# Gate rows of two expert mixtures: from a product on TensorE to broadcasts by DMA within SBUF

### What does this kernel compute?

```python
# the first mixture (16 experts, hidden size 128)
gate_logits = x @ gate_w + gate_b
topk_vals, topk_idx = jax.lax.top_k(gate_logits, 2)
topk_w = jax.nn.softmax(topk_vals, axis=-1)
h = jax.nn.relu(jnp.einsum('bsh,ehf->bsef', x, w1) + b1)
expert_out = jnp.einsum('bsef,efh->bseh', h, w2) + b2
sel = jnp.take_along_axis(expert_out, topk_idx[:, :, :, None], axis=2)
moe = jnp.sum(topk_w[..., None] * sel, axis=2)
y = x + moe
mixture = (y - mean(y)) / sqrt(var(y) + eps) * gamma + beta
...
# the second mixture (8 experts, hidden size 256)
combine = jnp.sum(topk_probs[..., None] * jax.nn.one_hot(topk_idx, E, dtype=x.dtype), axis=-2)
for e in range(E):
    h = jax.nn.relu(jnp.einsum('bsd,hd->bsh', x, W1[e]) + b1[e])
    y = jnp.einsum('bsh,dh->bsd', h, W2[e]) + b2[e]
    out = out + combine[..., e:e + 1] * y
```

### What was edited?

Gate rows are written by DMA. The fp32 gates are transposed as they are, one row per expert, and copied to `gT`. SyncE then issues, for each of the 36 combinations of a group and a pair of experts (24 and 12), two transfers within SBUF, each of which repeats one row of `gT` (up to 384 fp32 numbers) on 64 partitions of a ring of 8 buffers; before, a ring of 3 was filled by ScalarE. The split into three bf16 parts on GpSimd, the `spread` product and ScalarE's copy of it are gone. The PSUM bank that they used becomes the third bank of pair sums (`YR` 2 to 3). In the first mixture GpSimd now makes the plain normalized rows (`keep_plain`, 9 instructions) and, for two of the three groups, the product with gamma and the addition that follows it; VectorE did both. The transpose of the second group's gates comes one unit earlier, and the steps of the feed (`feed_scale`, `feed_enter`, `feed_drive`) stand at new places of VectorE's program.

```diff
@@ -999,9 +993,8 @@
         own[n] = sb(n, [P, NT])
-    for n in ("is1", "is2", "gate", "gate_rest"):
+    for n in ("is1", "is2", "gate"):
         own[n] = sb(n, [P, NT, E])
-    own["gate_part"] = sb("gate_part", [P, NT, PARTS * EINS], BF16)
     return own
...
@@ -1021,10 +1014,10 @@
     BEHIND = 4
-    ZR, HR, YR, CR = 2, shared["hidden"].shape[1], 2, shared["gate_rows"].shape[1]
+    ZR, HR, YR, CR = 2, shared["hidden"].shape[1], 3, GATE_RING
     TURN, LOGITS, GATES, OUT, LATE = range(5)
-    WARM_SCAN, LATE_SPREAD = 14, BEHIND if feed else None
-    TURN_AT, LOGITS_AT, GATES_AT = ((-1, 6, 10), (-1, 7, 12), (4, 11, 17)) if feed else ((-1, 2, 10), (-1, 4, 12), (3, 7, 15))
+    WARM_SCAN = 14
+    TURN_AT, LOGITS_AT, GATES_AT = ((-1, 6, 10), (-1, 7, 12), (4, 10, 17)) if feed else ((-1, 2, 10), (-1, 4, 12), (3, 7, 15))
     OUT_AT, LATE_AT = [UN * (k + 1) + 6 for k in range(NCH)], [18, 19] if feed else []
...
@@ -1034,15 +1027,14 @@
         sem(n) for n in ("set_up", "normed", "misc_full", "misc_free", "xd_ready", "looked", "best", "gap_ready", "gap_exp", "chosen"))
-    split, kept, spread_done, spread_kept, hidden_done, relu_done, summed, weighed, joined, added = (
-        sem(n) for n in ("split", "kept", "spread", "spread_kept", "hidden", "relu", "summed", "weighed", "joined", "added"))
+    kept, hidden_done, relu_done, summed, weighed, joined, added = (sem(n) for n in ("kept", "hidden", "relu", "summed", "weighed", "joined", "added"))
+    rows_in = [sem(f"rows_in{i}") for i in range(CR)]
     sent, second_scaled = g.sent, sem("second_scaled")
     norm, xn, plain, fnorm, vnorm = (own.get(n) for n in ("norm", "xn", "plain", "fnorm", "vnorm"))
     xd, gT, gate_rows, hidden, term, acc = (shared[name] for name, _, _ in SHARED)
     logit, top, top_at, at, gap, gap_e, den, wt1, wt2 = (own[n] for n in ("logit", "top", "top_at", "at", "gap", "gap_e", "den", "wt1", "wt2"))
-    is1, is2, gate, gate_rest, gate_part = (own[n] for n in ("is1", "is2", "gate", "gate_rest", "gate_part"))
-    p_z, p_y = bank[:, 0:4, :].rearrange("p (s q) n -> p s q n", s=2), bank[:, 4:6, :]
-    p_c, p_w, p_w_bf = bank[:, 6, :], bank[:, 7, :], bank[:, 7, :].bitcast(BF16)
+    is1, is2, gate = (own[n] for n in ("is1", "is2", "gate"))
+    p_z, p_y, p_w = bank[:, 0:4, :].rearrange("p (s q) n -> p s q n", s=2), bank[:, 4:7, :], bank[:, 7, :]
 
...
@@ -1060,6 +1052,15 @@
     def sync(sp):
+        for j in range(NCH * PR):
+            k, pr = divmod(j, PR)
+            if pr == 0:
+                sp.wait_ge(kept, k + 1)
+            if j >= CR:
+                sp.wait_ge(weighed, j - CR + 1)
+            for q in range(2):
+                e = 2 * pr + q
+                sp.dma_start(gate_rows[q * D:q * D + D, j % CR, 0:width(k)], gT[e:e + 1, cols_of(k)].unsqueeze(1).to_broadcast([1, D, width(k)])).then_inc(rows_in[j % CR], 16)
         if not feed:
...
@@ -1074,47 +1075,43 @@
         nc.gpsimd.memset(top_at[:, FULL, :], 0).then_inc(set_up, 1)
-        def split_gates(k):
-
-            ts = tiles_of(k)
-            part = lambda a: gate_part[:, ts, EINS * a:EINS * a + E]
-            pool.wait_ge(chosen, 8 * k + 8)
-            pool.wait_ge(set_up, 4)
-            nc.gpsimd.tensor_copy(part(0), gate[:, ts, :]).then_inc(split, 1)
-            pool.wait_ge(split, 4 * k + 1)
-            nc.gpsimd.tensor_tensor(gate_rest[:, ts, :], gate[:, ts, :], part(0), ALU.subtract).then_inc(split, 1)
-            pool.wait_ge(split, 4 * k + 2)
-            nc.gpsimd.tensor_copy(part(1), gate_rest[:, ts, :]).then_inc(split, 1)
-            pool.wait_ge(split, 4 * k + 3)
-            nc.gpsimd.tensor_tensor(part(2), gate_rest[:, ts, :], part(1), ALU.subtract).then_inc(split, 1)
+        def keep_plain(k):
+
+            norm_wait(pool, norm, k)
+            for t in range(*CHUNKS[k]):
+                nc.gpsimd.tensor_scalar(plain[:, t, :], hid[:, t, :], mean_of(norm, t), scale_of(norm, t), ALU.subtract, ALU.mult).then_inc(plained, 1)
 
         def add_beta(k):
             lo, hi = CHUNKS[k]
+            keep_plain(k)
             pool.wait_ge(normed, k + 1)
-            pool.wait_ge(plained, k + 1)
+            pool.wait_ge(plained, hi)
             pool.wait_ge(g.late_in, LATE_IN)
             nc.gpsimd.tensor_tensor(hid[:, lo:hi, :], hid[:, lo:hi, :], g.beta[:, :].unsqueeze(1).to_broadcast([P, hi - lo, D]), ALU.add).then_inc(beta_in, 1)
 
-        nc.gpsimd.memset(gate_part[:, :, :], 0.0).then_inc(set_up, 1)
         if feed:
             norm_root(g, norm, pool, 0)
-            split_gates(0)
             for k in range(1, NCH):
                 norm_root(g, norm, pool, k)
             recall["set_up"](pool)
             add_beta(0)
             for k in range(1, NCH):
-                split_gates(k)
                 add_beta(k)
         else:
             recall["gpsimd"](pool, lambda: norm_root(g, norm, pool, 0))
             for k in range(1, NCH):
                 norm_root(g, norm, pool, k)
-            for k in range(NCH):
-                split_gates(k)
         if feed:
             for k in range(NCH):
                 norm_root(g, fnorm, pool, k)
+                if k < NCH - 1:
+                    lo, hi = CHUNKS[k]
+                    x = plain[:, lo:hi, :]
+                    pool.wait_ge(scaled, hi)
+                    nc.gpsimd.tensor_tensor(x, x, g.gamma[:, :].unsqueeze(1).to_broadcast([P, hi - lo, D]), ALU.mult).then_inc(widened, 1)
+                    pool.wait_ge(widened, k + 1)
+                    pool.wait_ge(beta_in, k + 1)
+                    nc.gpsimd.tensor_tensor(hid[:, lo:hi, :], hid[:, lo:hi, :], x, ALU.add).then_inc(entered, 1)
                 norm_root(g, vnorm, pool, k)
...
@@ -1144,26 +1141,16 @@
             elif what == GATES:
-                pe.wait_ge(split, 4 * k + 4)
+                pe.wait_ge(chosen, 8 * k + 8)
                 for t in range(lo, hi):
                     n, rows = (t - lo) * P, rows_of(t)
-                    last = nc.tensor.transpose(p_w_bf[0:PARTS * EINS, n:n + rows], gate_part[0:rows, t, :], g.eye_bf[0:rows, 0:rows])
+                    last = nc.tensor.transpose(p_w[0:E, n:n + rows], gate[0:rows, t, :], g.eye[0:rows, 0:rows])
             else:
                 pe.wait_ge(joined, PR * (k + 1))
                 for t in range(lo, hi):
                     n, d, rows = (t - lo) * P, (t - lo) * D, rows_of(t)
                     last = nc.tensor.matmul(p_w[0:rows, d:d + D], acc[:, k % 2, n:n + rows], g.twice[:, :], start=True, stop=True)
             last.then_inc(misc_full, 1)
-
-        def spread(j):
-
-            k, pr = divmod(j, PR)
-            if j:
-                pe.wait_ge(spread_kept, j)
-            if pr == 0:
-                pe.wait_ge(kept, k + 1)
-                pe.wait_ge(g.spread_in, 16)
-            nc.tensor.matmul(p_c[:, 0:width(k)], g.spread[:, pr * P:pr * P + P], gT[:, cols_of(k)], start=True, stop=True).then_inc(spread_done, 1)
 
...
@@ -1188,7 +1175,7 @@
             if feed and j < YR:
-                pe.wait_ge(attention["joined"], 2 + 2 * j)
+                pe.wait_ge(attention["joined"], (2, 4, 4)[j])
             for q in range(2):
...
@@ -1222,10 +1207,6 @@
             if n >= BEHIND:
-                if n == LATE_SPREAD:
-                    spread(0)
-                if HALVES == 1:
-                    spread(n + 1 - BEHIND)
                 second_layer(n - BEHIND)
...
@@ -1256,16 +1237,9 @@
             act.wait_ge(misc_full, use_of[k, GATES] + 1)
-            nc.scalar.copy(gT[:, cols_of(k)], p_w_bf[0:PARTS * EINS, 0:width(k)]).then_inc(kept, 1)
+            nc.scalar.copy(gT[0:E, cols_of(k)], p_w[0:E, 0:width(k)]).then_inc(kept, 1)
             act.wait_ge(kept, k + 1)
             act.sem_inc(misc_free, 1)
-
-        def keep_spread(j):
-            k = j // PR
-            act.wait_ge(spread_done, j + 1)
-            if j >= CR:
-                act.wait_ge(weighed, j - CR + 1)
-            nc.scalar.copy(gate_rows[:, j % CR, 0:width(k)], p_c[:, 0:width(k)]).then_inc(spread_kept, 1)
 
...
@@ -1302,14 +1274,10 @@
                 relu(n)
-            if n == LATE_SPREAD:
-                keep_spread(0)
             if feed and n == 0:
                 attention["keep_out"](act, 1)
                 soften(0)
                 attention["keep_out"](act, 2)
-            if n >= BEHIND and n % 2 and HALVES == 1:
-                keep_spread(n - BEHIND)
             for k, what in before(n):
...
@@ -1335,12 +1303,6 @@
             op.then_inc(normed, 1)
-
-        def keep_plain(k):
-
-            for t in range(*CHUNKS[k]):
-                op = nc.vector.tensor_scalar(plain[:, t, :], hid[:, t, :], mean_of(norm, t), scale_of(norm, t), ALU.subtract, ALU.mult)
-            op.then_inc(plained, 1)
 
...
@@ -1380,14 +1342,14 @@
 
-        rows_in = plain if feed else hid
+        base = plain if feed else hid
 
         def weigh(j):
 
             k, pr = divmod(j, PR)
             cols = slice(0, width(k))
```

(59 more changed lines are left out.)

### What does the profiler show before the change?

How to read it: one execution, slowest core, us unless ns; L and a number is a source line. 1 busy time by engine, 2 the same in 40 slices (tenths; PEclk the granted TensorE clock), 3 DMA queues, 4 the chain that set the end, 5 groups by cost and what they waited for, 6 DMA issues and landing times.

```text
span 329.0 us, 6831 instructions; the slowest of 8 cores (323.2 to 329.0 us)
## 1 busy us (share of the span) xinstructions
PE 273.9 (83%) x2555; PEld 131.6 (40%) x2555; DVE 218.6 (66%) x623; ACT 173.4 (53%) x340; POOL 50.0 (15%) x134
## 2 busy tenths in 40 slices
PE   8997658988998989889998969767566868799994
PEld 4553222224223323423643424324356645344452
DVE  1155979996699588513669766767988696544343
ACT  2134567985797699686476545411031202366550
POOL 3220021310310001101132120221201142310100
PEclk9799999997899799998999997957897995599999
DMA  6800650000000000000000000000000000000000
GB/s 197 273 2 5 173 151 3 3 0 2 2 2 2 0 3 2 2 0 2 3 0 1 3 0 0 2 0 1 0 2 0 4 1 0 1 3 0 14 12 9
DMA packets 5716, 7.24 MB, mean 22 GB/s; under 512 B 4090, under 2 KB 4540, under 8 KB 5428
## 3 DMA queue, kind: packets, MB, share of 16 engines
q1 hardware_dynamic: 5414, 6.71, 7.0%
q10 hardware_dynamic: 270, 0.11, 0.1%
HBM read 6.54 MB, written 0.27 MB: 21 GB/s over the span
## 4 chain that ended last, share of the span: by engine, by line
PE 49%; DVE 27%; issue 6%; ACT 6%; POOL 2%; DVEq 0%; POOLq 0%; ACTq 0%
DVE b_m L895 9%; PE bank L794 9%; PE bank L1179 7%; PE bank L1193 7%; PE bank L779 5%; PE bank L730 3%; ACT b_prob L881 3%; PE bank L763 2%; DVE m_acc L1407 2%; PE bank L707 2%; PE bank L1166 1%; DVE k_u_all L1623 1%; PE bank L1155 1%; PE bank L1673 1%; PE bank L1132 1%
## 5 line engine op out<-in xcount | busy, mean ns | idle before, releaser
L881 ACT ACTIVATE b_prob<-bank 128x512 f32<-128x512 f32 (+1 forms) x152 | 80.9, 585 | 19.7 <-PE bank L779 18.6
L895 DVE TENSOR_REDUCE b_m<-bank 128x2 f32<-128x1024 f32 x64 | 74.6, 1219 | 8.5 <-PE bank L730 8.4
L1275 ACT ACTIVATE m_hidden<-bank 128x768 f32<-128x768 f32 (+1 forms) x48 | 35.1, 756 | 21.7 <-PE bank L1179 21.3
L794 PE MATMUL bank<-b_prob,v_all 128*9 128x256 f32 x512 | 42.4, 406 | 0.0
L779 PE MATMUL bank<-q_st,k_st 64*128 64x512 bf16 (+1 forms) x216 | 30.9, 324 | 5.0 <-ACT b_prob L881 4.3
L730 PE MATMUL bank<-k_st,q_st 64*128 64x512 bf16 x128 | 25.3, 397 | 5.3 <-DVE b_m L895 4.5
L1268 ACT COPY m_gate_rows<-bank 128x384 f32<-128x384 f32 (+1 forms) x36 | 16.3, 452 | 18.2 <-PE bank L1166 18.2
L1193 PE MATMUL bank<-m_hidden,d_w 128*64 128x384 f32 (+1 forms) x96 | 18.3, 492 | 6.3 <-DVE m_term L1398 6.3
L1179 PE MATMUL bank<-m_xd,n_w 64*128 64x384 f32 (+1 forms) x96 | 21.7, 545 | 1.7 <-DVE k_answer L1867 1.7
L1398 DVE SCALAR_TENSOR_TENSOR m_term<-bank,d_b,m_gate_rows 128x384 f32<-128x384 f32 (+1 forms) x21 | 12.2, 582 | 13.0 <-PE bank L1193 9.5
L1179 PE MATMUL bank<-m_xd,d_w 64*128 64x384 f32 (+1 forms) x96 | 20.5, 515 | 0.0
(11 more groups left out here) (297 smaller groups left out, 449.8 us busy)
## 6 DMA issues: line engine op xcount, KB each, us to landing
xt<-in_x SPq DMA_DIRECT2D x2, 1088.0 KB, 10.2
d_w<-in_L_ffn_rows SPq DMA_DIRECT2D x1, 520.0 KB, 11.7
d_last<-in_L_ffn_last SPq DMA_DIRECT2D x1, 520.0 KB, 13.3
n_w<-in_L_ffn_rows SPq DMA_DIRECT2D x1, 516.0 KB, 4.3
n_last<-in_L_ffn_last SPq DMA_DIRECT2D x1, 516.0 KB, 5.1
d_w<-in_L_ffn_w SPq DMA_DIRECT2D x1, 512.0 KB, 4.0
n_w<-in_L_ffn_w SPq DMA_DIRECT2D x1, 512.0 KB, 4.4
w_raw<-in_L_tok_W SPq DMA_DIRECT2D x1, 288.0 KB
```

The costliest lines, as they stand in the source:

```text
L794: last = nc.tensor.matmul(p_o[r:r + DH + 1, cols], v_all[:, y, 2 * j + e, :], prob[:, slot(e, y), cols], start=(t == 0 and half == 0), sto ...
L881: nc.scalar.activation(prob[:, U % RING, 0:w], p_s[:, U % S_RING, 0:w], ACT.Exp, scale=float(D) ** -0.5).then_inc(exp_done, 1)
L895: nc.vector.tensor_reduce(m3[:, pair, i // 2, i % 2], out, axis=AX.X, op=ALU.max).then_inc(freed_dve, 1)
L1275: nc.scalar.activation(hidden[:, n % HR, :, 0:width(k)], p_z[:, n % ZR, :, 0:width(k)], ACT.Relu).then_inc(relu_done, 1)
```

### What were the times without the change?

| what | before |
|---|---|
| median of 3 runs | 335.62 us (333.87 to 337.01) |
| the profiled execution's own time | 332.39 us |
| its span on the slowest core (core 6) | 329.0 us |
| spans of the 8 cores | 323.2 to 329.0 us |
| TensorE (PE) busy | 273.9 us (83%) |
| VectorE (DVE) busy | 218.6 us (66%) |
| ScalarE (ACT) busy | 173.4 us (53%) |
| GpSimd (POOL) busy | 50.0 us (15%) |
| mean granted TensorE clock, core 6 | 0.915 |

### What was expected?

TensorE was taken as the bound, with VectorE close behind in the first mixture. Nearly 3.8 us in the second mixture and perhaps 4 of 7.7 in the first made about 7.5 us, from 335.6 to 328, range 322 to 337.

### Did it help?

Change in run time: +30.8%.

The changed kernel takes 438.06 us (median of 10 runs, 436.74 to 438.73) against 335.22 us for the kernel before in the same comparison: ratio 1.308, 95% interval 1.3053 to 1.3106. It is 31% slower. The profiled execution took 437.3 us. In some executions of these kernels the cores of one die run at a lower granted clock and the time is some per cent longer: the ratios leave these out, while the medians given for the experiments include them, which moves a median by less than 0.6 us.

The account below looks back on a forecast made before the run.

Parts of the forecast that it names:

- one transfer of that size lands in 1.8 us: Gate rows of both mixtures: a 96 KB transfer within SBUF lands in 1.8 us, met once per group of tiles, mostly covered.
- The case for slower: First mixture: one queue's transfers do not overlap, 3.6 us per pair, 86 us instead of 61, some 360 in all; slower 0.17.
- TensorE's relief: Both mixtures: 36 spread products (11.5 us) and 2.8 us of idling leave TensorE, at most 14.3 us, about 7.5 us gained.
- The sum: Whole kernel: gains of the second and first mixture together about 7.5 us, from 335.6 to 328 us.
- nearly all of 3.8 us: Second mixture: twelve of the 36 products leave TensorE, and nearly the whole 3.8 us comes back.
- 4 us for the product taken off TensorE: First mixture: of 7.7 us taken off TensorE perhaps 4 come back, with VectorE busy 44.31 of 61 us.
- VectorE's waits on GpSimd: First mixture: VectorE, working in order, waits on GpSimd for the feed products, one reason for only 4 of 7.7 us.

### Why was the prediction wrong?

The prediction was 328 us, with 322 to 337 as the range; the changed kernel took 438.06 us.

**Main cause.** Each of the 72 transfers repeats one row, that is one partition, on 64 partitions, and the rows of four experts in succession lie on neighbouring partitions. Their reads were served largely one after another at about 27 GB/s: 96 KB in 3.6 us, and a pair needs two such transfers, while in the kernel before a pair of the first mixture took 2.2 us from weighing to weighing (53.5 us over 24 pairs). With 72 transfers of the same bytes and the same destination, but each read from 64 partitions, the kernel took 325.4 us instead of 438.1. With the rows merely reordered so that successive transfers read partitions four apart, it took 345.3 us. With half the bytes in as many packets it took 336.4 us. The Trainium skill (SBUF — State Buffer, Door 1: The DMA port swizzle) puts partitions 0 to 3 on one of 16 DMA ports, 4 to 7 on another, and gives 27.6 GB/s as measured for partitions 0 to 3 with a transfer of 1 MiB. The trace agrees, with 27.3 GB/s in the long issues and shorter ones where the source passes to the next four.

**The step that failed: one transfer of that size lands in 1.8 us, and its latency is mostly hidden.** The 1.8 us came from a transfer of 96 KB of the kernel's output, which reads 128 partitions. It has the size of the new transfer and not its shape. For a source of 64 partitions the figure was nearly right: landing took 2.2 us in the median, and the ring of eight and the four units ahead did hide it (1.6 us of waits on VectorE). For a source of one partition landing took 11.3 us in the median and no ring hides it, since it was throughput that was short, not latency. The prediction counted a cost once for each group of tiles, and put it at next to nothing, that was paid at every pair: VectorE waited 119.8 us for transfers. (It also took all 72 transfers as 96 KB; 24 of them, those of the last group of tiles, have 72 KB.)

**The case for slower was named and under-priced.** It had two transfers per pair that do not overlap, 3.6 us a pair, 86 us for the first mixture and some 360 us in all. Transfers did queue up, but one of 96 KB holds the queue up to 3.6 us and not 1.8. Two in full succession would be 7.2 us a pair; first to last weighing took 122.7 us in the first mixture, 5.1 us a pair, as some transfers are smaller and some overlap. The second mixture, which that case left alone, went from 32.8 to 59.7 us.

**With rows that come in time the change is worth about 10 us, where 7.5 us was the forecast for TensorE's relief; that they lie so close is luck.** The kernel with 64 source partitions keeps everything else of the change, and comes to 325.4 us where 328 was predicted. But 4.9 of its 10.6 us are also gained when the kernel before gets GpSimd's part alone, its plain rows and feed products with the feed steps at their new places (336.05 to 331.18 us). The sum did not count that part as a gain. The second mixture was to give back nearly all of 3.8 us; first to last weighing went from 32.8 to 31.0 us, 1.8 less. The first mixture was to give 4 us for the product taken off TensorE. On the slowest cores no gain of it is seen there: 50.3 us from first to last weighing, against 49.8 with GpSimd's part alone and the product kept. But three of the eight cores took 49 to 50 us in that execution and five 46 to 47: in the median of the eight it is 46.7 against 49.8 us, so that removing the product and ScalarE's copy, with the third bank, was worth some 3 us there. On the slowest core (core 3) the granted clock in this stretch was 0.85, between its two levels, and the second-layer matmuls of the first mixture took 537 ns in the mean; on core 0, with 46.3 us from first to last weighing, they took 476.

**GpSimd's products and plain rows were treated as a brake, and are a gain.** The prediction counted VectorE's waits on GpSimd against the sum. Alone on the kernel before, this part gave a ratio of 0.982 (0.976 to 0.989), and took the first mixture from 53.5 to 49.8 us. That it shortens the queue of VectorE, which works in order and is nearly as loaded as TensorE there, fits this but was not shown apart from the new order of its steps.

**The smaller losses.** The first weighing started later, and the stretch between the mixtures grew, for the same cause. From the first issue of a mixture's gate rows to its first weighing the changed kernel took 9.4 us in either mixture (164.1 to 173.5 us, 360.5 to 369.9 us); with 64 source partitions it took 3.2 and 4.1 us (165.7 to 168.9 us, 282.9 to 287.0 us).

**What stays open.** That the shared path belongs to groups of exactly four partitions rests on the period of the issues and on two orders of rows, all within partitions 0 to 15. In the kernel with 64 source partitions each partition was copied to itself; sources other than the destinations were not tried. Why the interleaved rows stop at 71 to 75 GB/s in the first mixture, with four groups of about 27 GB/s each in turn, is not known.

### What carries over to other kernels?

A transfer is priced by its shape and not by its size alone: ask how many partitions it reads, and which, and take the duration from a row with the same. A row broadcast from one SBUF partition to many ran here at the pace of that one partition's path, 27 GB/s, so put the sources of such broadcasts on several groups of partitions, order them so that neighbours in the queue read different groups, or make fewer bytes of them. Before giving TensorE's or ScalarE's work to the DMA engines, compare bytes per step over that rate with the time of a step, for throughput, and only then ask whether the latency is hidden. Here that was 2 x 96 KB at 27.3 GB/s, an estimate of 7.2 us, against the 2.2 us of a pair.

### What did the runs show of the hardware?

- Sixteen busy DMA engines need not mean much moved: 0.81 busy at 33 GB/s over the first mixture; with the rows' sources interleaved 0.83 busy at 70 GB/s; with 64 sources 0.36 busy at 82 GB/s.
- A slow transfer shows at the issuer: the first three issues of a mixture lasted 0.5 to 0.8 us, the fourth 3.4 or 3.6, and later ones up to 3.60. From then on the issue's length reads as the time for which one transfer holds the queue (about 1.8 us with half the bytes).
- Transfers in succession whose sources lie four partitions apart overlap: 70 GB/s together with sources in four groups of four partitions, 54 to 56 GB/s with two groups, against the 27.3 GB/s of a long issue.
